# Attention with a gated feed-forward on eight cores: fillers of the first and last block regrouped, gate bursts moved

**Profile.** How to read it: one execution, slowest core, us unless ns; L and a number is a source line. 1 busy time by engine, 2 the same in 40 slices (tenths; PEclk the granted TensorE clock), 3 DMA queues, 4 the chain that set the end, 5 groups by cost and what they waited for, 6 DMA issues and landing times.

```text
span 602.6 us, 9560 instructions; the slowest of 8 cores (597.5 to 602.6 us)
## 1 busy us (share of the span) xinstructions
PE 523.0 (87%) x2688; PEld 209.4 (35%) x2688; DVE 226.2 (38%) x335; ACT 405.2 (67%) x501; POOL 122.4 (20%) x157
## 2 busy tenths in 40 slices
PE   2889879988888898998989999999997859999796
PEld 1334324333333343333333333333332314333242
DVE  6346645444621211443132231011220104777845
ACT  3155556765777667888698877877888737776540
POOL 4033221111130110111111001001010101073725
PEclk9999889988999999999999999999999969999999
DMA  7932334123020210110111112111000032534223
GB/s 187 252 125 54 113 105 168 49 90 97 29 81 7 72 36 0 53 45 9 36 36 36 35 37 71 36 35 36 1 0 1 18 140 71 168 112 141 80 97 141
DMA packets 17488, 43.68 MB, mean 72 GB/s; under 512 B 2336, under 2 KB 2336, under 8 KB 17056
## 3 DMA queue, kind: packets, MB, share of 16 engines
q1 hardware_dynamic: 17440, 43.07, 22.8%
HBM read 34.67 MB, written 8.39 MB: 71 GB/s over the span
## 4 chain that ended last, share of the span: by engine, by line
PE 61%; ACT 17%; issue 11%; DVE 7%; DMA 2%; ACTq 0%; DVEq 0%; SPq 0%
PE PSF L539 31%; PE PSS L551 10%; PE PSO L569 10%; ACT PT L715 10%; PE PSO L571 8%; ACT Rb L725 2%; ACT Rb L724 2%; DVE QA L679 2%; DVE QA L678 1%; ACT L696 1%; DMA wo_sb<-wo 1%; DVE QA L638 1%; ACT XG L703 1%; PE PSF L505 1%; DVE esb L669 1%
## 5 line engine op out<-in xcount | busy, mean ns | idle before, releaser
L715 ACT ACTIVATE PT<-PSS,neg 128x1024 f16<-128x1024 f32 (+1 forms) x320 | 299.8, 982 | 135.0 <-PE PSS L551 133.4
L742 POOL TENSOR_TENSOR PT<-PT,tri_sb 128x256 f16<-128x256 f16 x128 | 86.3, 683 | 467.0 <-ACT PT L715 463.2
L539 PE MATMUL PSF<-XG,wqk 128*128 128x512 f16 x512 | 126.4, 382 | 0.0
L569 PE MATMUL PSO<-PT,Vp 128*128 128x512 f16 (+1 forms) x320 | 113.1, 359 | 8.6 <-DVE QA L679 8.6
L551 PE MATMUL PSS<-QA,KT 64*128 64x512 f16 (+3 forms) x640 | 98.1, 356 | 25.2 <-ACT PT L715 15.4
L571 PE MATMUL PSO<-PT,Vp 128*128 128x512 f16 (+1 forms) x320 | 110.5, 356 | 0.0
L539 PE MATMUL PSF<-wv_sb,XG 128*128 128x512 f16 x256 | 68.0, 393 | 3.4 <-DVE QA L638 1.9
L539 PEld LDWEIGHTS PSF<-XG,wqk 128*128 128x128 f16 x512 | 49.2, 99 | 53.9 <-issue 2.8
L539 PE MATMUL PSF<-Weff,XG 128*128 128x512 f16 x256 | 57.8, 379 | 10.4 <-ACT XG L703 10.4
L539 PE MATMUL PSF<-wo_sb,QA 128*128 128x512 f16 x224 | 55.7, 386 | 12.1 <-DMA wo_sb<-wo 8.0
L551 PEld LDWEIGHTS PSS<-QA,KT 64*128 64x128 f16 x640 | 27.3, 94 | 105.8 <-issue 103.7
(11 more groups left out here) (39 smaller groups left out, 282.2 us busy)
## 6 DMA issues: line engine op xcount, KB each, us to landing
wqk<-wqk SPq DMA_DIRECT2D x32, 512.0 KB, 3.5
xin<-x SPq DMA_DIRECT2D x24, 256.0 KB, 3.4
out<-esb SPq DMA_DIRECT2D x24, 256.0 KB, 2.2
wbuf<-wT SPq DMA_DIRECT2D x16, 256.0 KB, 3.2
wv_sb<-wv SPq DMA_DIRECT2D x2, 1024.0 KB, 12.3
wo_sb<-wo SPq DMA_DIRECT2D x1, 2048.0 KB, 7.8
out<-elast SPq DMA_DIRECT2D x8, 256.0 KB, 2.2
xfirst<-x SPq DMA_DIRECT2D x4, 256.0 KB, 4.5
```

Of the source, the lines that this page charges most:

```text
L539: ins = pe.matmul(ps(n), l, r, start=ec == 0, stop=ec == ECH - 1)
L569: pe.matmul(PSO[:, 0, off:512], Vp[:, sc, p, 0:128], PT[u % 6][:, 0, off:512], start=first, stop=last)
L715: act.activation(PT[u % 6][:, :, off:512], PSS[:, 2 * t[2]:2 * t[2] + 2, off:512], AF.Exp, bias=neg2[:], scale=0.125).then_inc(s_exp, 1)
L742: pool.tensor_tensor(a, a, tri2, ALU.mult).then_inc(s_mask, 1)
```

**Old kernel.**

| what | value |
|---|---|
| time, median of 3 | 606.57 us (604.56 to 661.15) |
| profiled execution, its own time | 604.22 us |
| its span, slowest core | 602.6 us (cores 597.5 to 602.6 us) |
| granted TensorE clock, mean of a core | 0.976 to 0.985 |
| PE busy | 523.0 us (87%) |
| ACT busy | 405.2 us (67%) |
| DVE busy | 226.2 us (38%) |
| POOL busy | 122.4 us (20%) |
| chain of waits by engine | PE 61%, ACT 17%, issue 11%, DVE 7%, DMA 2% |

**Task.**

```python
xn = layernorm(x)                                  # x: 8 x 2048 x 1024, float16
q = (xn @ wq.T + bq) * 64 ** -0.5                  # 16 heads of 64
k, v = xn @ wk.T + bk, xn @ wv.T + bv
attn = softmax(q @ k.T + causal_mask)              # for each head, 2048 x 2048
s = (attn @ v) @ wo.T + bo
pooled = xn.reshape(..., 16, 64).sum(axis=-2)
g = silu(xn @ weight.T + pooled @ disha)           # 1024 x 1024, disha 64 x 1024
out = x + s * g
```

**Patch.** In the last block the remaining keys and queries are all placed in the first two pairs, and the V and O tiles are spread anew. In the first block keys and queries run one pair further ahead. Two gate bursts take place one pair earlier each, one after (2, 7) instead of after (3, 0), and one filler tile is placed ahead of every burst. Statistics, layer-norm steps, the sums of the feed-forward weights and two kinds of load are held back in the list while a normalisation (NRM) is due. The XB steps of GpSimd, which prepare the last block's outputs, begin in pair 5 instead of 6. The memset of ones in Vp waits for the fourth layer-norm tile.

```diff
--- before.py
+++ after.py
@@ -39,8 +39,12 @@
     v0, v1 = ([("V", tt, h) for tt in range(n, n + 4)] for h in range(2))
     if tc == 3:
         o = [("O", tt, h) for tt in range(12) for h in range(2)]
-        return [K[2] + K[3], K[4] + K[5], K[6] + K[7] + v1[:1], v1[1:3], v1[3:] + o[:3], o[3:10], o[10:17], o[17:]]
-    q = [K[1] if tc == 0 else v0, K[2] + v1[:1], K[3] + v1[1:2], K[4] + v1[2:], K[5], K[6], K[7], K[8] + K[9]]
+        return [K[2] + K[3] + K[4], K[5] + K[6] + K[7] + v1[:1], v1[1:2], v1[2:] + o[:1], o[1:7], o[7:13], o[13:19],
+                o[19:]]
+    if tc == 0:
+        q = [K[1] + K[2], K[3] + v1[:1], K[4] + v1[1:2], K[5] + v1[2:], K[6], K[7], K[8], K[9]]
+    else:
+        q = [v0, K[2] + v1[:1], K[3] + v1[1:2], K[4] + v1[2:], K[5], K[6], K[7], K[8] + K[9]]
     if tc == 2:
 
         v3 = [("V", tt, 0) for tt in range(12, 16)]
@@ -56,8 +60,8 @@
 
 
 
-GATES = {(1, 5): (0, 1), (1, 6): (2, 3), (1, 7): (4, 5), (2, 2): (6, 7), (2, 7): (8, 9), (3, 0): (10, 11),
-         (3, 2): (12, 13), (3, 3): (14, 15)}
+GATES = {(1, 5): (0, 1), (1, 6): (2, 3), (1, 7): (4, 5), (2, 2): (6, 7), (2, 6): (8, 9), (2, 7): (10, 11),
+         (3, 1): (12, 13), (3, 2): (14, 15)}
 
 WEIGHT = {"T": 2, "LN": 0, "WEFF": 0}
 
@@ -80,9 +84,13 @@
         now[0] += us
         for d in sorted(x for x in due if x[0] <= now[0]):
 
-            if not (burst[0] and d[2][0] in ("LNR", "LNA", "XL")):
-                due.remove(d)
-                order.append(d[2])
+            if burst[0] and d[2][0] in ("LNR", "LNA", "XL"):
+                continue
+
+            if d[2][0] in ("LNS", "LNA", "WEFF", "WL", "XL") and any(x[2][0] == "NRM" for x in due):
+                continue
+            due.remove(d)
+            order.append(d[2])
 
     def tile(kind, *which):
         n = len(tiles)
@@ -118,11 +126,12 @@
         evict(n)
 
     def ln(tt):
-        order.append(("LNS", tt))
-        later(2.5, "LNR", tt)
-        later(4.0, "LNA", tt)
+        wait = max([0.0] + [x[0] - now[0] for x in due if x[2][0] == "NRM"])
+        later(wait, "LNS", tt)
+        later(wait + 2.5, "LNR", tt)
+        later(wait + 4.0, "LNA", tt)
         if tt + 2 < NTT:
-            later(5.5, "XL", tt + 2)
+            later(wait + 5.5, "XL", tt + 2)
 
 
     order += [("LNS", 0), ("LNR", 0), ("LNA", 0), ("LNS", 1), ("LNR", 1), ("LNS", 2), ("LNR", 2)]
@@ -151,12 +160,12 @@
                     ln(w[1])
                     continue
                 if w[0] == "WEFF":
-                    order.append(w)
+                    later(0.0, *w)
                     if w[1] + 2 < 2 * ECH:
-                        order.append(("WL", w[1] + 2))
+                        later(0.01, "WL", w[1] + 2)
                     continue
                 if w[0] == "T":
-                    for d in sorted(x for x in due if x[2][0] in ("LNR", "LNA") and x[2][1] == w[1]):
+                    for d in sorted(x for x in due if x[2][0] in ("LNS", "LNR", "LNA") and x[2][1] == w[1]):
                         due.remove(d)
                         order.append(d[2])
                     whole(*w)
@@ -244,10 +253,11 @@
                         emitted += needed(q, [("V", sc, r // 4)])
                     end = values(lag.pop(0))
                 order.append(("E", b, 1))
-                if tc == 3 and p >= 6 and units[0][1] in ((2, 6, 10, 14) if p == 6 else (0, 2, 6, 8)):
+                if tc == 3 and (p, i) in ((5, 2), (5, 5), (6, 0), (6, 3), (6, 6), (7, 1), (7, 3), (7, 5)):
                     order.append(("XB",) + xb.pop(0))
                 if end in GATES:
-                    emitted += gate(GATES[end])
+
+                    emitted += fill(q, ECH) + gate(GATES[end])
                 due_by += share[i] * scale
                 want = int(due_by + 0.5) - emitted
                 if want > 0:
@@ -730,6 +740,8 @@
         def gpsimd_program(pool):
             pool.memset(neg2[:], -2.0)
             pool.memset(epsc[:], 1e-5).then_inc(s_cst0, 1)
+
+            pool.wait_ge(s_xn, 4)
             pool.memset(Vp[:, :, :, 64:128].rearrange("p t q c -> p (t q) c"), 1.0).then_inc(s_ones, 1)
             pool.wait_ge(s_tri, 16)
             for t in ORDER:
```

**Estimate beforehand.** The prediction took TensorE to bound the kernel nearly everywhere, busy 523.0 of 602.6 us, so only waits could go. Its terms, -10 - 6 - 4 + 5 = -15, took 605.5 to about 591 us, range 581 to 600.

**Effect.** New time over old: 0.9734, so faster.

| what | before | after |
|---|---|---|
| median beside each other | 605.57 us | 588.87 us (587.58 to 590.74) |
| ratio | | 0.9734, 95% interval 0.9692 to 0.9776 |
| profiled span, slowest core | 602.6 us | 587.5 us |
| spans of the eight cores | 597.5 to 602.6 us | 579.4 to 587.5 us |
| PE busy | 523.0 us | 523.9 us |

The ratio counts undisturbed runs only; a disturbed run of the kernel before, at 661.15 us, is left out of it. The kernel is 2.7% faster, about 16.1 us (0.0266 x 605.57). TensorE does the same 2688 matmuls in the same busy time, so all of it is idle time that went.

A forecast was written before the change was run, and what follows sets the result against it.

The forecast's parts named there:

- The load of the output weights: Last block, after the last gate burst: covering the 8.0 us wait for wo and its slow clock brings -10 us.
- The filler tile ahead of each burst: All eight gate bursts: 1.7 us of filler covers most of the 1.3 us mean stall behind ScalarE, -6 us.
- The first block: Running a pair ahead and holding layer norm back cut query and normalisation waits; VectorE is busy too, so only -4 us.
- Waits for exp in the thin pairs of the last block: Pair 2 has one value tile and a burst, so TensorE idles behind ScalarE; waits grow 4 to 5 us, booked +5.
- The danger named: Last block, thin pairs 2 and 3: ScalarE becomes the bound, idle stretches lower TensorE's clock; two more give about 613 us.

**Why the prediction was right.**

The change was forecast at 591 us, in a range of 581 to 600, and took 588.87 us. The total was right, but largely by luck: of its four terms three were far off (by 11, 7.5 and 5 us), not all to the same side, and they cancelled. The main cause of the gain is the order of the work, in two parts of similar size. The last block's fillers with the moved bursts, put alone into the kernel before, gave 9.7 us, mostly the wait for the output weights, 9.1 us over the cores, that went without coming back. The first part (keys and queries a pair ahead, layer norm held behind the normalisation, a memset of GpSimd later) gave 11.5 us more on top of that, with 7.6 us fewer waits. The filler tile ahead of the bursts then costs 5.1 us, since the change without it takes 582.87 us. -9.7 - 11.5 + 5.1 = -16.1 is the measured gain; it closes by construction, because each term is the difference between one run and the next. Each but the first is uncertain by about 3 us, the first by 2.

- **The load of the output weights, booked at -10.** The wait of 8.0 us and the clock at 0.74 in its window are gone, and the part that covers it measured -9.7. But that part also holds the thin pairs, which were booked at +5 beside it, so the forecast for the whole part was -5. The reason held only in part. With the load covered in the kernel before and the bursts left where they were, no wait for it was left, yet the kernel gained 2.9 us: 3.4 us came back in waits for exp and 4.0 us in waits for output evictions. With keys and bursts moved too these did not come back (15.4 and 2.6 us). Which of the moved pieces does this stays open.
- **The filler tile ahead of each burst, booked at -6.** This is the step that failed: "One filler tile ahead, 8 x 0.22 = 1.7 us, covers most of the mean stall of 1.3 us." It does, 10.4 us became 1.2 us, but the wait came back at the scores behind the burst, where ScalarE, with its exps, two table loads and four Silus, was busy 1.99 of 2 us and TensorE 0.29. The tile alone in the kernel before raised the waits for exp from 15.4 to 24.3 us and made it 8.2 us slower; taken out of the changed kernel it gave 5.1 us. What makes it a loss and not a draw goes with the clock: behind the first burst the granted clock fell to 0.50, and over the cores and runs it is 0.983 with the tile and 0.992 without.
- **The first block, booked at -4.** The mechanism held, the size was off by a factor of two to three: 9.6 us beside the tile, 11.5 us without it. The lead of the keys alone gave 4.2 us and layer norm behind the normalisation 5.3 us. The forecast discounted the waits for queries because VectorE was busy there too. What the runs show is that the order of its queue sets the wait: all waits for queries fell from 12.4 to 3.0 us over the cores, with VectorE as busy as before (226.2 and 224.8 us).
- **Waits for exp in the thin pairs of the last block, booked at +5.** They rose by 9.1 us in the changed kernel, which looks like a hit. But with the last block's part alone they were 15.1 us, as before: all of the rise belongs to the tile. The place was wrong too: only 2.4 us of the rise lie between 400 and 500 us, where those pairs run (5.1 to 7.5 us over the cores).
- **The danger named, a clock that falls again and again in pairs 2 and 3.** It came, behind the bursts, which in the last block run inside pairs 2 and 3, and behind earlier ones too. It cost far less than was feared: the fall behind the first burst (0.75, 0.50 and 0.90 in three windows of 2 us) is 1.7 us of clock, and most others are as long, where the forecast put a stretch at 10 us. Its 613 us for two such stretches is a slip as well; 591 + 2 x 10 is 611.

The Trainium skill, "TensorE: Matmul & The Clock Gate", Part 1, says the gate sets the clock "based on how busy the PE has been recently". The trace agrees in so far as, behind the first burst, 0.50 came after a window with 0.29 of 2 us busy (with the filler tile), and 1.00 stayed where the worst windows held 1.03 and 0.89 us (without it). One such window alone does not tell: in the kernel before one with 0.42 of 2 us busy (core 6, 187 to 189 us), between two full ones, was followed by 1.00.

**What to carry to other kernels.**

Where two engines meet in a burst, add up both chains before covering a stall: if the other engine's is the longer, a filler ahead of the stall only moves the idle time, and the place it moves to can cost the clock (5.1 us here, 8.2 us alone). Order a shared queue by who is waited for: putting the normalisation and the query evictions ahead of work with slack was worth 9.6 to 11.5 us, and covering the one visible 8 us stall without moving other work 2.9 us. A forecast whose sum is right is not yet a reason that is right: undo each part alone.

**What the runs showed of the hardware that was not expected.**

The clock fell although no single wait of TensorE in the burst was long. Behind the changed kernel's first burst (core 5) its two waits for exp are 1.8 and 0.5 us, and the clock was 0.50 from 188 to 190 us. In the kernel before, waits of up to 2.3 us for a G tile, each between two runs of 16 products, left the clock at 1.00 from 160 to 440 us on all eight cores. The length of one wait does not tell whether the clock will fall.

A memset of GpSimd held up VectorE until its end. Before, the first layer-norm product starts beside the 6.92 us memset of Vp and takes 2.29 us; the changed kernel moves the memset back to 19.00 us, and the same product takes 0.55 us. The rows of before, and of after:

```profile
1.13 6.92 POOL L733 MEMSET Vp<- 128x8192 f16 x1
6.05 2.29 DVE L601 TENSOR_SCALAR xn<-xfirst,mv,rstd 128x1024 f16<-128x1024 f16 x1 [0.79 <-ACT rstd L694]
```

```profile
6.74 0.55 DVE L611 TENSOR_SCALAR xn<-xfirst,mv,rstd 128x1024 f16<-128x1024 f16 x1 [0.80 <-ACT rstd L704]
19.00 6.92 POOL L745 MEMSET Vp<- 128x8192 f16 x1 [17.81 <-DVE xn L611]
25.43 0.52 DVE L638 CAST bqk<-bqk 128x16 f32<-128x16 f16 x1
```

The memset of before ends at 8.05 us and the product at 8.34. On the eight cores the product starts between 6.05 and 7.02 us, takes 2.29 to 1.31 us, and ends at 8.32 to 8.34 us on every one. In the kernel after, a small cast that takes 0.16 us without the memset takes 0.52 us beside it and ends at 25.95 us, the memset at 25.92. Other operations of VectorE beside the memset are not longer: the statistics take 0.69 us and the value evictions from PSUM 0.69 us with it and without.

The Trainium skill, "SBUF — State Buffer", Terms, on the shared port pair, says that VectorE and GpSimd arbitrate for it, that it is held for the full instruction and that the loser fully blocks. The trace agrees: the product, begun 4.92 us into the memset, was held for what was left of it.

Whether moving the memset bought time is not shown, since it was not moved alone. The long unbroken run of value, key and query products begins at 21.2 us before and at 21.1 us after, and in the changed kernel's profile the chain to it runs over a load of x of 10.6 us, which the chain of before does not have.
